# Moving the attention add, the normalised copies and their low part within the feed-forward's step

**Trace summary.** The page is one execution under the profiler, slowest core; times in us unless marked ns, Lnnn a source line. Parts: engine busy times, 40 slices in busy tenths (PEclk is TensorE's granted clock), DMA queues, the critical chain, the costliest instruction groups (busy, mean ns, idle before and its releaser), DMA issues. The chain is left out here.

```text
span 3953.9 us, 89490 instructions
## 1 busy us (share of the span) xinstructions
PE 3436.5 (87%) x30146; PEld 2459.7 (62%) x30338; DVE 3311.4 (84%) x6733; ACT 2782.4 (70%) x5562; POOL 2314.6 (59%) x2188
## 2 busy tenths in 40 slices
PE   5887798988989989989899889898899898898995
PEld 2443566666666666656666666666666666666663
DVE  7996888889888889878889878889788889888884
ACT  5664577777777777767777767777777777777773
POOL 1221665666666656656666656666566566666661
PEclk8998899999999999999999999999999999999997
DMA  1000200000100000100000100000100000000000
GB/s 53 0 0 9 54 2 0 0 0 5 26 2 0 0 0 5 26 2 0 0 0 5 26 2 0 0 0 5 27 1 0 0 1 5 3 1 0 0 1 22
DMA packets 29153, 28.05 MB, mean 7 GB/s; under 512 B 8596, under 2 KB 26306, under 8 KB 27618
## 3 DMA queue, kind: packets, MB, share of 16 engines
q1 hardware_dynamic: 28898, 24.85, 2.5%
HBM read 22.75 MB, written 2.10 MB: 6 GB/s over the span
## 5 line engine op out<-in xcount | busy, mean ns | idle before, releaser
L1233 POOL TENSOR_TENSOR b_qk<-b_qk,b_other 128x512 f32<-128x512 f32 x768 | 968.6, 1280 | 352.7 <-DVE b_other L932 352.7
L1240 POOL TENSOR_TENSOR b_qk<-b_qk,b_inv 128x512 f32<-128x512 f32 x768 | 780.0, 1047 | 362.5 <-DVE b_inv L983 362.5
L1345 PE MATMUL b_mix<-b_y,b_wvo 128*128 128x128 f32 x6144 | 774.6, 280 | 40.9 <-ACT b_y L1092 40.9
L1345 PEld LDWEIGHTS b_mix<-b_y,b_wvo 128*128 128x128 f32 x6144 | 728.5, 195 | 75.1 <-ACT b_y L1092 75.1
L1073 ACT ACTIVATE b_sq<-b_proj 128x512 f32<-128x512 f32 x768 | 447.9, 600 | 269.2 <-DVE b_other L932 263.6
L1316 PE MATMUL b_turned<-b_probT,b_keys 32*128 32x512 f32 x1536 | 443.0, 698 | 142.7 <-DVE XT L890 142.7
L930 DVE TENSOR_TENSOR b_qk<-b_proj,b_table 128x512 f32<-128x512 f32 x768 | 525.1, 684 | 41.1 <-PE b_proj L1294 10.4
L940 DVE TENSOR_REDUCE b_ss<-b_sq 128x8 f32<-128x512 f32 x768 | 491.2, 670 | 49.6 <-ACT b_sq L1073 31.5
L932 DVE TENSOR_TENSOR b_other<-b_proj,b_table 128x512 f32<-128x512 f32 x768 | 521.7, 679 | 0.0
L1248 POOL TENSOR_TENSOR b_prob<-b_prob,b_total 128x512 f32<-128x512 f32 x384 | 399.9, 1062 | 197.3 <-DVE b_total L1014 197.3
L1084 ACT ACTIVATE b_kT<-b_turned 64x512 f32<-64x512 f32 x768 | 450.3, 586 | 4.6
(11 more groups left out here) (206 smaller groups left out, 6152.1 us busy)
## 6 DMA issues: line engine op xcount, KB each, us to landing
b_wqk<-in_Wqkv_dram SPq DMA_DIRECT2D x6, 1024.0 KB, 5.4
b_wvT<-in_WvT_dram SPq DMA_DIRECT2D x6, 512.0 KB, 7.5
b_wo<-in_Wo_dram SPq DMA_DIRECT2D x6, 512.0 KB, 9.5
a_xin<-in_xT_dram SPq DMA_DIRECT2D x1, 2048.0 KB, 7.8
a_xtok<-in_x_dram SPq DMA_DIRECT2D x8, 256.0 KB, 6.7
out_dram<-c_tok SPq DMA_DIRECT2D x8, 256.0 KB, 2.3
b_wqk<-in_W_dram SPq DMA_DIRECT2D x6, 341.0 KB, 2.9
b_qk_scale<-in_qk_scale_dram SPq DMA_DIRECT2D x6, 128.0 KB, 5.5
```

The lines of the kernel that those rows point to most:

```text
L1233: pool.tensor_tensor(qk[:, i, j, :], qk[:, i, j, :], other[:, j, :], ALU.add).then_inc(rope_summed.sem, 1)
L1240: pool.tensor_tensor(x, x, inv[:, i, 8 * j:8 * j + 8].unsqueeze(2).to_broadcast([P, 8, DH]), ALU.mult).then_inc(normed.sem, 1)
L1345: mm = pe.matmul(mix[:, 0, 0:P], wvo[:, 2 * c + h, :], y[:, c, h, :], start=(h == 0 and c == 0), stop=(h == 1 and c == PAIRS - 1))
```

**Starting point.**

| what | before |
|---|---|
| median of 3 runs | 3950.36 us (3946.17 to 3951.92) |
| the profiled execution's own time | 3955.73 us |
| its span | 3953.9 us |
| PE busy | 3436.5 us, 87% |
| DVE busy | 3311.4 us, 84% |
| ACT busy | 2782.4 us, 70% |
| POOL busy | 2314.6 us, 59% |
| mean granted TensorE clock | 0.945 |
| attention add, L890 | x192, mean 286 ns |
| norm's scale, L915, 128x4 | x48, mean 1230 ns (L913, L917, L919 of the same shape: 160 to 162 ns) |

**Task.**

```python
for i in range(6):
    x = attn_layer(shift_tokens(x), Wqkv[i], q_scale[i], k_scale[i], Wo[i]) + x
    x = ffn_layer(shift_tokens(x), ln_g[i], ln_b[i], W1[i], b1[i], W2[i], b2[i]) + x

def attn_layer(x, ...):          # 16 heads of 64, windows of 32 tokens
    q, k, v = split(x @ Wqkv)
    q, k = rotary(l2norm(q) * qs), rotary(l2norm(k) * ksc)
    attn = softmax(q @ look(k).T * 8 + mask)
    return (attn @ look(v)) @ Wo

def ffn_layer(x, ...):
    xn = (x - mu) / sqrt(var + 1e-05) * g + bln
    a, gate = split(xn @ W1 + b1)
    return a * gelu(gate) @ W2 + b2
```

**Patch.** On VectorE the attention add of step t=3 is issued before `norm_scale`, behind the rotation of the third projection, where before it stood behind all four projections and their sums. On ScalarE the copies `xn_hi` and `xnT` are both issued before `exp(0)` and `exp(1)`; before the order was `exp(0)`, `xn_hi`, `exp(1)`, `xnT`. On VectorE the low part `xn_lo` is issued before the two sums of the probabilities, where before it stood behind them.

```diff
@@ vector, body
                             if prev and t == 3 and j == 2:
+                                add_attention()
                                 norm_scale()
...
                         if not cur:
                             norm_statistics()
                             norm_scale()
-                        add_attention()
+                            add_attention()
...
+                    if prev and t == 3:
+                        wait(dve, f_scaled, it - 1)
+                        dve.tensor_tensor(xn_lo[:, :], xnT, xn_hi[:, :].bitcast(F32), ALU.subtract).then_inc(f_low.sem, 1)
                     if l1:
                         for j in range(2):
                             wait(dve, exped, n - 1, j)
                             if j == 0:
                                 wait(dve, weighed, n - 2)
                             dve.tensor_reduce(half_heads(total, j), half_heads(prob, j), AX.X, ALU.add).then_inc(totalled.sem, 1)
-                    if prev and t == 3:
-                        wait(dve, f_scaled, it - 1)
-                        dve.tensor_tensor(xn_lo[:, :], xnT, xn_hi[:, :].bitcast(F32), ALU.subtract).then_inc(f_low.sem, 1)
@@ scalar, body
                         if l1:
                             carry()
+                        scale_norm(xn_hi[:, :])
+                        scale_norm(xnT)
+                        if l1:
                             exp(0)
-                        scale_norm(xn_hi[:, :])
-                        if l1:
                             exp(1)
-                        scale_norm(xnT)
                         act.preload_act_table_set("gelu_and_others")
```

**Forecast.** The prediction took the feed-forward step to be bound by a chain of waits, no engine full. An earlier add and mix move gelu, gating and the next step 3.6 us earlier: 47 x 3.6 = 169 us, 3781 us, range 3742 to 3828.

**Outcome.** Run time went down by 2.7%.

The changed kernel takes 3842.33 us (median of 4 runs, 3839.74 to 3845.91) beside 3950.09 us for the kernel before (3946.17 to 3951.92): a ratio of 0.973, 95% interval 0.9718 to 0.9743. It is faster by 108 us, where 169 were forecast.

The account below looks back on a forecast made before the run.

Parts of the forecast that it names:

- The wait: TensorE's mix of the windows waits for VectorE's attention add: 142.7 us over the kernel, some 3.0 us in each of 47 steps.
- a chain of waits: The feed-forward's step of a sample, about 29 us long, twice the other three's 14 us, with no engine full.
- ran through the low part: Low part may wait for GpSimd, ending near 2053.0 instead of 2056.7; gelu, gating and next step then move 3.6 us earlier.
- if the clock stays low: Case where TensorE's clock isn't lifted by the earlier mix: 3.0 us a step are left, 3809 us in all.
- the factor 47: The 3.6 us of one feed-forward step taken for all: 47 x 3.6 = 169 us, giving 3781 us.
- the prediction's way to the other side: Add waits in VectorE's queue for projected attention or keys, later exps delay sums and weights: 0.5 us a step, 3974 us; slower 0.03.
- the order of copies and exps alone: On ScalarE both exps stand behind both copies; gelu waits for the table load behind all four either way, so little changes.

**Why the time fell by 108 us and not by 169.**

**The main cause is TensorE's clock.** Most of a sample's feed-forward lies in one step of about 29 us, of which there are 47; 31 of them are ordinary, the others also split weights or belong to the second sample of a layer. Before, TensorE sat idle for 3.3 us in each ordinary step waiting for VectorE's attention add; the granted clock fell to half, and 29 of the 31 spent 6.9 us at it. With the order of before untouched and that idle time filled with 13 matmuls of no use, the kernel took 3856.5 us (0.976 of before) and its ordinary steps 26.16 us in place of 28.84. With the add moved alone it took 3858.8 us (0.9767), and with the copies and the low part moved alone 3950.9 us (0.9984). So the add's early place is what pays, and it pays mainly by keeping TensorE at full clock: filling TensorE's idle time took 96 us off the kernel before and only 29 us off the changed one, so by this measure some 68 of the 108 us are clock, with a little half clock left in the closing steps (named below) of both filled kernels.

The Trainium skill, TensorE: Matmul & The Clock Gate, section "What's actually happening", says that half rate is the default and activity lifts it, and that there are just two levels. The traces agree: stretches within these steps show 1.00 or 0.50 (2.4 or 1.2 GHz), and three ordinary steps with the same work took 24.76, 25.49 and 26.29 us with 0, 3.6 and 6.8 us at half clock.

**The wait was read rightly for an ordinary step**: the step is a chain of waits, the mix of the windows waited for the add, the add's inputs were there early, and it could run with no more work for VectorE. The mix started 3.4 us earlier, where 3.3 were forecast, and the high copy of the normalised tokens came 4.5 us earlier.

**That the 31 ordinary steps gained 3.52 us, where 3.6 were forecast, is luck in part: two misses cancelled.** The forecast ran through the low part: it was to wait for GpSimd, end 19.9 us into the step, and move the gelu with it. It ended at 19.0, and the gelu didn't wait for it. In the 13 steps at full clock the gelu began as the table load ended, and these steps gained 4.1 us. In the other 18 TensorE was at half clock in the products with the high copy, the gelu waited for the products behind them, and they gained 2.5 to 3.4 us. The prediction had no term for this.

**The clock was priced too low.** The prediction took 3.0 us as what is left if the clock stays low, and the clock as an addition of 0.6. Half clock cost an ordinary step 2.7 us before (28.84 us, and 26.16 with the idle time filled) and 0.6 in the changed kernel (25.32, and 24.73 filled): 2.1 of the 3.52 us. At full clock on both sides the orders are worth 1.4 us. The two don't simply add: four steps of the changed kernel had as much time at half clock as those of before, 6.8 us, and still took only 26.2 to 26.3 us, 2.7 less, not far from the 3.0. Half clock lies later in the step there, in the products with the high copy and not in the mix. An idle time of TensorE is left in the changed kernel as well: ScalarE has to take the root of the squares before it copies the mix, the copies start 3.9 us behind the start of the mix, and TensorE idles for 1.55 us. In 18 of 31 steps 3.6 to 6.8 us at half clock followed; with that idle time filled by six matmuls of no use, none did, and the kernel took 3813.5 us (0.965).

**The step that failed is the factor 47.** The prediction worked out 3.6 us for one ordinary step and multiplied by all 47 feed-forward steps. Fifteen of them are different. The five that split the next layer's weights ("closing") were to gain 3.6 us and lost 3.0 (26.66 to 29.63 us), which is 33 us of the 61 us by which the gain fell short; the step behind each of them lost another 1.0, 5 us in all. The five that split W1 gained 1.3 us instead of 3.6, another 11. The trace of the kernel before held a warning: the mix waited only 1.3 us for the add in a closing step, not 3.0, and these steps were at full clock from 9.6 us on.

In the closing steps the keys come late, 10.8 us into the step (10.7 before), behind 6.8 us at half clock near the start of the step; where only 3.4 us at half clock stood there, they came at 8.8 to 8.9. So the add, now ahead of the fourth rotation in VectorE's queue, waited 2.58 us there (and 1.15 in the steps that split W1); the low part took 1.53 us instead of 0.68. VectorE came 1.9 us later to the gated product for which TensorE waits, TensorE idled 2.94 us instead of 1.50, and it ran the end of the step at half clock, which cost the other 1.1 us. That is the prediction's way to the other side, an add that waits in VectorE's queue for the keys: the wait came true in ten of the 47 steps, a loss in five. With the add late in the five closing steps alone, they took 27.7 us, and the kernel 3834.7 us (0.9692). With the add early and the old orders of copies and low part they took 26.5 us, with the add late and the new orders (in all steps) 27.0. So neither move alone makes the loss; it takes both. The low part isn't needed for most of it: with it alone back behind the sums they took 28.4 us. Nor is the long wait for the keys: in three closing steps of the kernel with the six extra matmuls the add waited only 0.6 to 0.7 us, and they took 28.3 to 28.4. The three kernels with both the add and the copies early all have half clock at the end of their closing steps, those with only one of the two early have none there. What share each cause has stays open, as no kernel with both kept the clock up in these steps.

**Two smaller points.** The prediction said that the order of copies and exps alone gives or takes little: right in sum (3950.9 us, 0.9984, with both orders but without the early add; and with the early add and the low part behind the sums, 3859.6 us with the copies ahead of the exps against 3858.8 with the old order), though the closing steps took 28.4 us in place of 26.5 by it and those that split W1 31.5 in place of 32.8. It gave no price of its own to the low part's place ahead of the sums; that place was worth 13 to 17 us (0.9762 and 3859.6 us with the low part behind them, 0.973 and 3842.3 us ahead). It expected the low part to wait until GpSimd's four multiplications were done, 19.3 us into the step; it ran between them, from 17.91 to 18.99, with 1.08 us for its length in place of 0.69, so that wait was there but short.

**What to carry to other kernels.**

Price an idle time of TensorE twice: by the wait, and by the matmuls that run at half clock behind it. A quick test tells the two apart before anything is reordered: fill the idle time with matmuls into a bank that is overwritten, and see what the step takes. And before one step's gain is multiplied, look at each kind of step in the pipeline: an instruction moved ahead in an in-order queue must have its inputs ready in all of them, and in ten steps of 47 this one did not.

**What the runs showed of the hardware.**

A TensorE idle time as short as 1.55 us, with one of 0.94 us soon behind it, was followed by half clock in 18 of 31 equal steps and not in the other 13; with the first cut to 0.20 us and the second left, half clock followed in none of the 31. The same idle time doesn't always do the same: with both orders changed and the add late, TensorE waited 3.3 us for the add in a step, and of the 31 ordinary steps 18 had about 7 us at half clock, twelve 3.4 and one none. At half clock the matmul of 512 columns takes 0.63 us in the profile instead of 0.39.

Small VectorE operations with both operands in SBUF stretched beside GpSimd: of the four 128x4 operations of the norm's scale, 0.16 us each, it was the one that met a GpSimd operation that took 1.2 us (L915 before, 1230 ns on the mean; L913 after, 1079 ns, once the add had moved the four by 0.2 us). The Trainium skill, SBUF — State Buffer, section "SBUF: two separate sides", says that such an operation and one of GpSimd that reads SBUF exclude each other for a whole instruction. The trace agrees for those small ones: L913 starts at 1987.10 beside a GpSimd operation that runs from 1987.07 to 1988.34, and ends at 1988.36. The low part, 128x512, didn't have to wait for a whole row of GpSimd operations: it took 1.08 us in place of 0.69 among four multiplications, and these took 4.49 us in place of 4.04.
